# Loads and a zero fill moved across a block boundary, and jobs re-placed in an attention pipeline

**Trace summary.** How to read it: one execution, slowest core, us unless ns; L and a number is a source line. 1 busy time by engine, 2 the same in 40 slices (tenths; PEclk the granted TensorE clock), 3 DMA queues, 4 the chain that set the end, 5 groups by cost and what they waited for, 6 DMA issues and landing times. The chain is left out here.

```text
span 3073.6 us, 43673 instructions
## 1 busy us (share of the span) xinstructions
PE 2458.7 (80%) x16566; PEld 1991.2 (65%) x16566; DVE 1980.3 (64%) x4449; ACT 1507.6 (49%) x2566; POOL 792.7 (26%) x699
## 2 busy tenths in 40 slices
PE   0677888887658999999876999999999387767675
PEld 0454555544347888888755999999999245455544
DVE  1478888887544767666554656656665358686867
ACT  0346566665435655566443444445444155454433
POOL 0234343432222244444441000000000561515020
PEclk9878888987679999999988999999999688889887
DMA  8300000000010011100003334334332511111000
GB/s 294 133 2 1 16 15 15 8 8 8 8 37 1 2 43 42 42 30 20 19 19 135 118 115 148 115 117 147 114 119 88 161 42 37 57 36 56 0 15 14
DMA packets 152616, 184.22 MB, mean 60 GB/s; under 512 B 21560, under 2 KB 118101, under 8 KB 152408
## 3 DMA queue, kind: packets, MB, share of 16 engines
q1 hardware_dynamic: 140120, 154.29, 15.3%
q0 software_dynamic: 12288, 27.15, 2.9%
HBM read 116.38 MB, written 71.43 MB: 61 GB/s over the span
## 5 line engine op out<-in xcount | busy, mean ns | idle before, releaser
L2342 POOL DMA_INDIRECT picked<-expert_out,so x128 | 126.4, 988 | 868.7 <-DMA so<-slots 765.2
L157 PE MATMUL SC<-Xhi,Whi 128*128 128x320 f32 x1024 | 319.9, 312 | 7.1 <-DVE Wlo L2135 5.3
L157 PE MATMUL SC<-Xhi,Wlo 128*128 128x320 f32 x1024 | 316.9, 309 | 0.0
L157 PE MATMUL SC<-Xlo,Whi 128*128 128x320 f32 x1024 | 316.9, 309 | 0.0
L614 POOL TENSOR_TENSOR PR<-PR,rs 128x616 f32<-128x616 f32 x128 | 157.7, 1232 | 430.9 <-DVE rs L1001 430.8
L1371 POOL TENSOR_TENSOR ff_Hlo<-ff_HF,ff_Hhi 128x512 fp32r<-128x512 f32 x112 | 147.9, 1321 | 418.9 <-ACT ff_Hhi L1504 418.9
L157 PEld LDWEIGHTS SC<-Xhi,Whi 128*128 128x128 f32 x1024 | 193.0, 188 | 7.8 <-DVE Wlo L2135 5.7
L2112 ACT ACTIVATE Hhi<-HF 128x320 fp32r<-128x320 f32 x256 | 120.6, 471 | 154.7 <-DVE HF L2165 154.7
L157 PEld LDWEIGHTS SC<-Xlo,Whi 128*128 128x128 f32 x1024 | 193.1, 189 | 0.0
L157 PEld LDWEIGHTS SC<-Xhi,Wlo 128*128 128x128 f32 x1024 | 192.7, 188 | 0.0
L2154 DVE TENSOR_TENSOR Hlo<-HF,Hhi 128x320 fp32r<-128x320 f32 x256 | 125.4, 490 | 104.3 <-ACT Hhi L2112 104.3
(11 more groups left out here) (479 smaller groups left out, 7035.9 us busy)
## 6 DMA issues: line engine op xcount, KB each, us to landing
expert_in<-zeros SPq DMA_DIRECT2D x4, 5120.0 KB, 31.9
rowsin<-expert_in SPq DMA_DIRECT2D x32, 640.0 KB, 6.0
expert_out<-rowsout SPq DMA_DIRECT2D x32, 640.0 KB, 4.0
Wraw<-L_wg SPq DMA_DIRECT2D x32, 512.0 KB, 6.9
Wraw<-L_wu SPq DMA_DIRECT2D x32, 512.0 KB, 7.1
Wraw<-L_wd SPq DMA_DIRECT2D x32, 512.0 KB, 7.9
X<-x SPq DMA_DIRECT2D x8, 512.0 KB, 4.5
x_after_l_attention<-X SPq DMA_DIRECT2D x8, 512.0 KB, 2.8
```

The costliest lines, as they stand in the source:

```text
L157: last = nc.tensor.matmul(out, lhs[l], rhs[r], start=start and n == 0, stop=stop and n == 2)
L2342: nc.gpsimd.indirect_dma_start(picked[g][:, t, k, :], None, oute[:, :], bass.IndirectOffsetOnAxis(ap=so[g][:, t, k:k + 1], axis=0)).then_i ...
```

**Old kernel.**

| | before |
|---|---|
| time, median of 3 runs (lowest to highest) | 3064.32 us (3060.5 to 3079.72) |
| the profiled execution: time, span | 3075.3 us, 3073.6 us |
| TensorE busy | 2458.7 us (80%) |
| VectorE busy | 1980.3 us (64%) |
| ScalarE busy | 1507.6 us (49%) |
| GpSimd busy | 792.7 us (26%) |
| granted TensorE clock, mean of the span | 0.903 |

**Task.**

```python
x = x + L0_attention(layernorm(x), ctx, ctx)      # 16 heads of 16, its own keys and values per head
x = x + L0_ffn(layernorm(x))                      # cluster and tile by argmax, spline, then layer norm
x = x + L1_attention(layernorm(x), ctx, ctx)      # 16 query heads share one key and value head; causal
x = x + L1_ffn(layernorm(x))                      # experts, top 2 of 8
x = x + L2_attention(layernorm(x), ctx)
x = x + L2_ffn(layernorm(x))                      # 32 experts with a capacity, tokens scattered to zeroed slots
x = x + L3_attention(ctx, ctx, layernorm(x))
x = x + L3_ffn(layernorm(x))
```

**Modification.** The late weights and the zero fill (`late_loads`, `NZERO`) are issued by SyncE in the pipeline's block, behind the loads of halves 2 to 4, instead of in the preparation's. Keys and values of batch 0 keep period -1, in slots 0 to 4; those of a later batch are made one period earlier than before, in slots 10 to 15 of an even period, and in the bank `wide` instead of `mid`. Layer 1's units of the last two halves begin at slot 5 instead of 8. On GpSimd three row additions and key expansions change their slots.

```diff
+EARLY = 5
+def context_of(h):
+    if h == -1:
+        return 0
+    return h // G + 1 if h % G == 0 and 0 < h // G + 1 < B else None
@@ attention_units
-                    at[(h + 1) * PERIOD + layer * UNITS + u] = len(units)
+                    at[(h + 1) * PERIOD + (EARLY if layer and half >= NH - 2 else layer * UNITS) + u] = len(units)
@@ preparation, SyncE
-                for dst, src in late_loads(a, W):
-                    sp.dma_start(dst, src).then_inc(late_in, 16)
-                for e in range(NZERO):
-                    sp.dma_start(buf[...], bc_at(zeros[:, :], 1, ZREP)).then_inc(zero_in, 16)
                 sp.wait_ge(first_in, 16 * len(first))
@@ pipeline, SyncE
                     for h in range(G, NXA):
                         load(h)
+                    for dst, src in late_loads(a, W):
+                        sp.dma_start(dst, src).then_inc(late_in, 16)
+                    for e in range(NZERO):
+                        sp.dma_start(buf[...], bc_at(zeros[:, :], 1, ZREP)).then_inc(zero_in, 16)
                     for h in range(-1, NH + 3):
                         if h >= 0 and h % G == 0 and h // G + 1 < B:
                             context(h // G + 1)
@@ GpSimd
-                            if s == 2 and 0 <= c2 < NH:
+                            if s == (3 if c2 >= NH - 2 else 5) and 0 <= c2 < NH and c2 % G == 0:
+                                keys_and_values1(c2 // G)
+                            if s == 6 and 0 <= c2 < NH:
                                 add_row(c2, bo1r, xn_c, bias1_added)
-                            if s == 3 and 0 <= c2 < NH and c2 % G == 0:
-                                keys_and_values1(c2 // G)
-                            if s == 10 and p < NH and p % G == 0:
+                            if s == 9 and p < NH and p % G == 0:
                                 keys0(p // G)
-                            if s == 10 and p < NH:
+                            if s == 11 and p < NH:
                                 add_row(p, bo0r, xn_p, bias0_added)
@@ ScalarE (take_keys on ScalarE, keys on TensorE and take_keys on VectorE: wide for mid throughout)
-                            if s == 6 and p < NH and p % G == 0:
-                                replicate(p // G)
-                            if s == 8 and p < NH and p % G == 0:
-                                take_keys(p // G)
+                            if s == (0 if c == 0 else 10) and c is not None:
+                                replicate(c)
+                            if s == (1 if c == 0 else 11) and c is not None:
+                                take_keys(c)
@@ TensorE
-                                if h % G == 0 and h // G < B:
-                                    pe.wait_ge(v_taken, h // G + 1)
+                                if context_of(h - 1) is not None:
+                                    pe.wait_ge(v_taken, context_of(h - 1) + 1)
...
-                            if s == 8 and p < NH and p % G == 0:
+                            if s == 10 and 0 <= h < NH:
                                 if c1 >= 0:
                                     pe.wait_ge(small_taken, c1 + 1)
-                                keys(p // G)
-                            if s == 9 and p < NH and p % G == 0:
+                                project_out(mid, 0, wo0, h, y0_psum)
+                            if s == (1 if c == 0 else 11) and c is not None:
                                 if c1 >= 0:
                                     pe.wait_ge(dir_taken, c1 + 1)
-                                values(p // G)
-                            if s == 10 and 0 <= h < NH:
-                                if p < NH and p % G == 0:
-                                    pe.wait_ge(kcol_ready, p // G + 1)
-                                    pe.wait_ge(v4_taken, 2 * (p // G + 1))
-                                elif c1 >= 0:
-                                    pe.wait_ge(small_taken, c1 + 1)
-                                project_out(mid, 0, wo0, h, y0_psum)
+                                keys(c)
+                            if s == (3 if c == 0 else 14) and c is not None:
+                                pe.wait_ge(kcol_ready, c + 1)
+                                pe.wait_ge(v4_taken, 2 * (c + 1))
+                                values(c)
@@ VectorE
-                            if s == 9 and p < NH and p % G == 0:
-                                take_keys(p // G)
+                            if s == (2 if c == 0 else 12) and c is not None:
+                                take_keys(c)
...
-                            if s == 10 and p < NH and p % G == 0:
-                                take_values(p // G, 0, BLK - 1, wide[:, :], v_psum, v_taken)
+                            if s == (4 if c == 0 else 15) and c is not None:
+                                take_values(c, 0, BLK - 1, wide[:, :], v_psum, v_taken)
```

More of the change, by code:

```diff
@@ L453, in _ @@
                     sp.dma_start(dst, src).then_inc(first_in, 16)
-                for dst, src in late_loads(a, W):
-                    sp.dma_start(dst, src).then_inc(late_in, 16)
-                for e in range(NZERO):
-                    sp.dma_start(buf[e * P * ZR * ZREP:(e + 1) * P * ZR * ZREP, :].rearrange("(p z r) n -> p z (r n)", p=P, r=ZR),
-                                 bc_at(zeros[:, :], 1, ZREP))\
-                        .then_inc(zero_in, 16)
                 sp.wait_ge(first_in, 16 * len(first))
@@ L596, in _ @@
                         load(h)
+                    for dst, src in late_loads(a, W):
+                        sp.dma_start(dst, src).then_inc(late_in, 16)
+                    for e in range(NZERO):
+                        sp.dma_start(buf[e * P * ZR * ZREP:(e + 1) * P * ZR * ZREP, :].rearrange("(p z r) n -> p z (r n)", p=P, r=ZR),
+                                     bc_at(zeros[:, :], 1, ZREP))\
+                            .then_inc(zero_in, 16)
                     for h in range(-1, NH + 3):
@@ L656, in _ @@
                     for h in range(-1, NH + 3):
-                        p, c1, c2 = h + 1, h - 1, h - 2
+                        p, c1, c2, c = h + 1, h - 1, h - 2, context_of(h)
                         for s in range(PERIOD):
@@ L727, in take_keys @@
                         for c in range(KC):
-                            nc.scalar.activation(kcol0[:, c, :], mid[:, c * CTXP:(c + 1) * CTXP], ACT.Identity, bias=bk0c[:, c:c + 1])
-                        nc.scalar.activation(kcol1[b % 2][:, :], mid[:, KC * CTXP:(KC + 1) * CTXP], ACT.Identity, bias=bk1c[:, :]).then_inc(kcol_ready, 1)
+                            nc.scalar.activation(kcol0[:, c, :], wide[:, c * CTXP:(c + 1) * CTXP], ACT.Identity, bias=bk0c[:, c:c + 1])
+                        nc.scalar.activation(kcol1[b % 2][:, :], wide[:, KC * CTXP:(KC + 1) * CTXP], ACT.Identity, bias=bk1c[:, :]).then_inc(kcol_ready, 1)
                     def take_sig(h):
@@ L863, in keys @@
                             for k in range(KC):
-                                nc.tensor.matmul(mid[:, c * CTXP:(c + 1) * CTXP], wk0[:, k, c * P:(c + 1) * P], ctxT[:, k, :], start=k == 0, stop=k == KC - 1)
+                                nc.tensor.matmul(wide[:, c * CTXP:(c + 1) * CTXP], wk0[:, k, c * P:(c + 1) * P], ctxT[:, k, :], start=k == 0, stop=k == KC - 1)
                         for k in range(KC):
-                            nc.tensor.matmul(mid[:, KC * CTXP:(KC + 1) * CTXP], wk1r[:, k, :, :].rearrange("p h d -> p (h d)"), ctxT[:, k, :],
+                            nc.tensor.matmul(wide[:, KC * CTXP:(KC + 1) * CTXP], wk1r[:, k, :, :].rearrange("p h d -> p (h d)"), ctxT[:, k, :],
                                              start=k == 0, stop=k == KC - 1)
@@ L869, in keys @@
                             for k in range(KC):
-                                nc.tensor.matmul(mid[:, V1AT + j * DH:V1AT + (j + 1) * DH], rep(j, k), wv1[:, k, :], start=k == 0, stop=k == KC - 1)
+                                nc.tensor.matmul(wide[:, V1AT + j * DH:V1AT + (j + 1) * DH], rep(j, k), wv1[:, k, :], start=k == 0, stop=k == KC - 1)
                         for k in range(KC):
-                            last = nc.tensor.matmul(mid[:, TOK:TOK + D], rep(BLK - 1, k), wv0[:, k, :], start=k == 0, stop=k == KC - 1)
+                            last = nc.tensor.matmul(wide[:, TOK:TOK + D], rep(BLK - 1, k), wv0[:, k, :], start=k == 0, stop=k == KC - 1)
                         last.then_inc(k_psum, 1)
@@ L913, in _ @@
                     for h in range(-1, NH + 3):
-                        p, c1, c2, c3 = h + 1, h - 1, h - 2, h - 3
+                        p, c1, c2, c3, c = h + 1, h - 1, h - 2, h - 3, context_of(h)
                         for s in range(PERIOD):
@@ L971, in _ @@
                                     pe.wait_ge(y0_taken, h + 1)
-                                else:
-                                    pe.wait_ge(kcol_ready, 1)
-                                    pe.wait_ge(v4_taken, 2)
```

(6 more changed lines are left out.)

**After the run.** Run time went down by 1.6%.

The kernel takes 3022.78 us (median of 4 runs, 3006.92 to 3026.86) against 3064.8 us before (4 runs, 3060.5 to 3079.72): a ratio of 0.9842, 95% interval 0.9819 to 0.9866.

What follows compares the result with a forecast made beforehand. The prediction placed the change in the attention pipeline, roughly the first 860 us, whose start a barrier held until SyncE had issued the zero fill. Gains of 30 + 2 + 8 = 40 us of 3064 gave 3025 us, 8 times in 10 within 3006 to 3044.

Steps and rivals of the forecast that it cites:

- The start, 49.4 us off the path: Attention pipeline's start: with late weights and zero fill issued behind the barrier, it starts near 30 instead of 79.46 us.
- The first layer norm behind keys and values, 9 us: First half-period: VectorE takes keys and values first, so statistics, apply and transposes follow instead of running beside: about 9 us back.
- The stall on batch 1's context, 10 us: After half 0's output projection: context queued behind the traffic lands near 112, stalling ScalarE and TensorE some 10 us more.
- Keys and values of later batches, 2 us gained: Batches 2 and 3: keys and values move from odd to even periods, freed of the output projection's bank: 2 us.
- The last attention jobs, 8 us: Attention's end: layer 1's jobs of half 6 start three slots earlier, where GpSimd waits 19.55 us: 8 us gained.
- 30 + 2 + 8: Whole gain: about 30 us from the front, 2 from later keys and values, 8 at the end; 40 of 3064 us.
- The slower case, near 3075 us: Late context's stall eats the whole 49 us, each moved key job lengthens an even period 9 us, no end gain.

Runs made afterwards that it cites:

- another kernel that keeps the wait: The kernel after the change, with layer 1's units of the last two halves back in slots 8 to 15: 3013.79 us, ratio 0.9829.

**Why the prediction was right in its time and wrong in its terms.**

The main cause of the outcome is the move of late weights and zero fill behind the barrier. With that part alone the kernel took 3013.68 us against 3066.77 before, a ratio of 0.9835 (0.9809 to 0.9861), about the whole change's 0.9842. The rest cancels itself: adding three of GpSimd's four re-placed jobs brought the time down to 2988.43 us, and adding the re-placed keys and values with the fourth brought it back up to 3013.79 us. What the earlier slots of the last attention jobs add to that, the medians do not resolve.

- **The start, 49.4 us off the path: right.** The trace shows 49.7 (29.79 against 79.46). The preparation's arithmetic had ended at 28.9, and only SyncE, issuing late weights and zero fill until 78.4, held the barrier.
- **The first layer norm behind keys and values, 9 us: right in kind, too small.** It took 12.2 us more from the start to the first score matmul (33.9 against 21.7), and as much with the loads put back ahead of the barrier. The transposes behind the norm start 9.8 us later than before, counted from the start; the other 2.4 us are these transposes and the first query projection, which took 1.97 and 5.14 us instead of 1.04 and 3.70 at a granted clock of 0.50 instead of 1.00.
- **The stall on batch 1's context, 10 us: right in kind, mis-sized.** The context landed at 110.8, near the 112 forecast, but the output projection came at 101.71, not near 94, so ScalarE's wait was only 7.20 us. The period of half 0 still grew by 19.4 us. Issuing that context ahead of the zero fill took 16.0 of them away: 12.0 from the wait on, and some 4 ahead of it, where the attention units met a granted clock of 0.77 instead of 0.59 in that execution. Against another kernel that keeps the wait and passes the units at 0.77 too, it took 13.8 us away. So the stall is 12 to 14 us. TensorE came out of it at a granted clock of 0.50, and 20 short matmuls took 4.37 us against 2.34 without the wait. The remaining 3.4 us of the period are batch 1's keys and values, now made in it. By this and the term before, the front part kept 18 us, not 30. The page "DMA: Bandwidth & Descriptors" of the Trainium skill, section "Queues, rings and completion order", states that each transfer engine takes a queue's descriptors in ring order; the trace agrees, since the context came with the end of the zero fill when issued behind it and without a wait when issued ahead.
- **Keys and values of later batches, 2 us gained: not contradicted, not shown.** Adding the re-placed keys and values to the moved loads and GpSimd jobs shortened periods 1 to 7 by 3.5 us (545.7 to 542.2), but two executions of kernels that run these periods alike differ by 4.4. With the two costs above, the re-placed keys and values lose 24.6 us by the end of the stage.
- **The last attention jobs, 8 us: 6.8 in their own stretch** (129.0 to 122.2 us), and only together with GpSimd's re-placed jobs: with the earlier slots but GpSimd's old order the stretch took 130.0 us, with the new order but the old slots 129.0. In the whole time the gain was not to be seen.
- **The step that failed is the sum itself: "30 + 2 + 8" has no term for GpSimd's re-placed jobs**, which the prediction names nowhere. With those jobs alone put back in their old slots the kernel took 3048.8 us, 26 more than after. GpSimd's own time hardly differs (790 against 794 us). What differs is VectorE's: a multiplication of 32 elements a partition, both inputs in SBUF, takes 0.19 us alone and 2.28 while GpSimd adds a row for 2.36 us. With the loads moved, re-placing two row additions and a key expansion on GpSimd took 22.2 us off VectorE's busy time and 23.3 off periods 1 to 7. The page "SBUF — State Buffer" of the Trainium skill, section "Who interferes with whom", states it as a rule: a VectorE instruction with two SBUF inputs contends with a GpSimd instruction that reads SBUF. The trace agrees, also in that the reductions beside the moved addition kept their 0.78 us.

That the time came out near 3025 us was luck in part, since errors cancelled. Periods 1 to 7 gave 32.7 us instead of 2: GpSimd's jobs account for 23 to 27 of them, and 7.3 lie in period 1. With the loads moved alone these 7.3 went with a higher clock for the same matmuls (0.84 against 0.74); after the whole change period 1 has 293 matmuls instead of 340, at 0.76. Against this the front lost 12 us more than forecast. The stage's gain of 57.6 us was also not all in the total, 48.5 us in the profiled execution: the unchanged code behind it took 9 us longer there, within the 16 us by which it varies over the eight profiles. The slower case, near 3075 us, does not follow from its own terms: with nothing left of the 49 us and 9 us more for each of batches 2 and 3 they give about 3082.

**What to carry to other kernels.**

Ask of a barrier which engine reaches it last, and count the issuing of large transfers as that engine's work: here the issuing of late weights and zero fill, 35.6 us for the zero fill alone, held back the start of the pipeline on all engines by 49.7 us. When transfers move behind others, look for the next small load in the same queue and what waits for it in order; here it cost 12 to 14 us for a load that could be issued first. And before a job moves on GpSimd, read what VectorE does in the old and in the new place: a small operation of ten times its usual length beside it is time to be had without removing any work.

**What the runs showed of the hardware that was not expected.**

- The stall of VectorE is not in its idle time: the blocked operation's own record is stretched (1757 ns on average over eight, 203 when the jobs moved), so it reads as busy time. One such stall is left in the kernel after: the comparison just ahead of that multiplication takes 1.19 us beside GpSimd's normalisation in seven of the eight halves, and 0.19 in the eighth, where no normalisation runs beside it.
- Compute beside saturated transfers was not slowed: with the loads moved alone, period 0 took 49.9 us at a DMA share of 1.05, and 50.0 us before at 0.07.
- A small load issued behind the zero fill held SyncE for 13.54 us at its issue; issued ahead of it, the same load took 0.38 us.
- With only the loads moved, the same instructions of period 1 took 65.0 us instead of 72.3, at a granted clock of 0.84 instead of 0.74. Why it was granted there stays open.
